# A residual convolution block on one core: dense weights passed input channel first as well, scaled during the depthwise steps, and both stages in one block

## What was changed

The weights are passed twice: as before (output channel first, now only for the sum of absolute values per output channel, which bounds the scale), and as `w3t` and `w1t`, prepared outside the kernel, with the input channel first. The scale per output channel then runs along the rows: two matmuls with a diagonal matrix write it to all partitions, and VectorE multiplies six pieces by it in steps 18 to 23. Transforms and the split into halves follow in steps 24 to 30, on GpSimd, ScalarE and VectorE. There are no weight transposes left. The loads stand in steps 2 to 6 and 11 to 17, the batch-norm values come as rows in step 1 and are turned by one transpose. Both stages stand in one block, each engine running its program of the second right behind that of the first. The first half image is loaded in step 30 and normalised on GpSimd, and ScalarE takes its first high halves within step 31.

```diff
+WT_SIZE = CT * 3 * C
+WLS = 32768.0
+W_ORDER = (0, 5, 1, 2, 3, 4)
...
-        depthwise(nc, sb, sem, bank, pair, mem, weights, consts, dw7, dwk, x3, vec_d, sc_d, dw_d, st_d)
-        dense(nc, sb, sem, bank, mem, x3, dw_d, st_d, out3)
+        first = depthwise(nc, root, sb, sem, bank, pair, mem, weights, consts, dw7, dwk, x3, vec_d, sc_d, dw_d, st_d)
+        second = dense(nc, root, sb, sem, bank, mem, x3, dw_d, st_d, out3)
+        block = root.enter_context(nc.Block())
+        @block.gpsimd
+        def _(pool):
+            first.pool(pool)
+        @block.sync
+        def _(sp):
+            first.sync(sp)
+            second.sync(sp)
...
+        @block.scalar
+        def _(act):
+            first.scalar(act, second.prepare_high)
+            second.scalar(act)
...
 # GpSimd
+            if is_step(n, 24):
+                pool.wait_ge(w_scaled, 6)
+                nc.gpsimd.tensor_scalar(wn[:, :, 0], wn[:, :, 0], 0.25, None, ALU.mult).then_inc(w_taps, 1)
+            if is_step(n, 25):
+                pool.wait_ge(w_scaled, 8)
+                nc.gpsimd.tensor_scalar(wn[:, :, 1], wn[:, :, 1], 1.0 / 6, None, ALU.mult).then_inc(w_taps, 1)
...
-            pool.wait_ge(w_full, W_GROUPS)
+        pool.wait_ge(t_full, CHUNKS * BLOCKS)
             for t in mem.xn:
                 nc.gpsimd.memset(t[:, 0:STEP_ROWS + 3:STEP_ROWS + 2, :], 0.0).then_inc(mem.pad_zero, 1)
                 nc.gpsimd.memset(t[:, 1:X_ROWS + 1, 0:WPAD:WPAD - 1], 0.0).then_inc(mem.pad_zero, 1)
+        pool.wait_ge(mem.first_loaded[0], 32)
+        for c in range(CT):
+            nc.gpsimd.tensor_scalar(mem.xn[c][:, 1:X_ROWS + 1, 1:W + 1], mem.X[0][:, c], mem.stp[0][:, c, 1:2],
+                                    mem.stp[0][:, c, 0:1], ALU.mult, ALU.add).then_inc(mem.xn_ready[c], 1)
...
 # SyncE
-            with nc.allow_non_contiguous_dma(reason="one value per channel"):
-                for i, bns in enumerate((bn1, bn2, bn3)):
-                    for j, a in enumerate(bns):
-                        sp.dma_start(pn[:, i, j, :], a.rearrange("(k p) -> p k", p=P)).then_inc(bn_loaded, 16)
...
-            sp.dma_start(ident[:], ident_d).then_inc(w_loaded, 16)
-            sp.dma_start(wn.rearrange("p k i t -> p k (i t)"),
-                         w3.rearrange("(k p) i y x -> p k (i y x)", p=P)).then_inc(w_loaded, 16)
-            sp.dma_start(wc, w1.rearrange("(k p) i y x -> p k (i y x)", p=P)).then_inc(w_loaded, 16)
...
+            if is_step(n, 1):
+                sp.dma_start(ident[:], ident_d).then_inc(ident_loaded, 16)
+                load_bn()
+            if 2 <= n < 7:
+                load_for_sums(n - 2)
+            if 11 <= n < 18:
+                load_weights(n - 11)
-                if is_step(n, CHUNKS - 1):
+            if is_step(n, CHUNKS - 2):
                     sp.wait_ge(xp_ready, CHUNKS * STRIPS)
                     for i in range(2):
                         sp.wait_ge(st_stored[i], 16 * CHUNKS // 2)
                     first_half(0)
+            if is_step(n, CHUNKS - 1):
+                sp.wait_ge(t_full, (CHUNKS - 1) * BLOCKS)
+                first_half(1)
             run(sp, step)
             store_out(CHUNKS - 1, 1)
-            sp.wait_ge(w_full, W_GROUPS)
-            first_half(1)
...
 # TensorE
-            def weights_group(g):
...
-                    for d in range(3):
-                        i = ci * 3 + d
-                        last = nc.tensor.transpose(T[g % 2][:, i * P:(i + 1) * P],
-                                                   wk[co][:, k, d, ci * P:(ci + 1) * P], ident[:])
-                last.then_inc(w_full, 1)
+        def weight_rows(n, i):
+            pe.wait_ge(w_diag, 2 * CT)
+            pe.wait_ge(q_var, n + 3)
+            for co in range(CT):
+                last = nc.tensor.matmul(GS[:, ROWS + co * P:ROWS + (co + 1) * P], ones, diag[:, i, co],
+                                        start=True, stop=True)
+            last.then_inc(w_rows, 1)
...
+        pe.wait_ge(w_low, KW)
+        pe.wait_ge(cv_free, CHUNKS * CC - 1)
...
 # ScalarE, in the steps
+                if n in (8, 9, 10) and c >= CC - 2:
+                    weight_sum((n - 8) * 2 + c - (CC - 2))
+                if is_step(n, 13) and c == CC - 1:
+                    weight_diagonals()
+                if is_step(n, 24) and c == CC - 1:
+                    weight_part()
+                if n in (CHUNKS - 6, CHUNKS - 5) and c == 5:
+                    weights_high(n - (CHUNKS - 6))
+                if n in (CHUNKS - 3, CHUNKS - 2) and c in (2, 4):
+                    weights_high((n - (CHUNKS - 3)) * 2 + 2 + (c - 2) // 2)
+                if is_step(n, CHUNKS - 1) and c in (3, 5):
+                    prepare_high(act, (c - 3) // 2)
...
 # VectorE, in the steps
-                if is_step(n, CHUNKS - 4):
-                    scale_weights(0, 2)
-                if is_step(n, CHUNKS - 3):
-                    scale_weights(1, 1)
-                    scale_weights(1, 2)
-                if is_step(n, CHUNKS - 2):
-                    for part in range(5):
-                        transform_weights(0, part)
...
+                    if 18 <= n < 24:
+                        scale_weights(n - 18)
+                    if n == 24:
+                        merge_weights()
+                    if n == 25:
+                        transform_weights(0)
+                    if n in (CHUNKS - 6, CHUNKS - 5):
+                        weights_low(n - (CHUNKS - 6))
+                    if n == CHUNKS - 4:
+                        transform_weights(1)
+                if n in (CHUNKS - 3, CHUNKS - 2):
+                    if c in (1, 3):
+                        transform_weights((n - (CHUNKS - 3)) * 2 + 2 + c // 2)
+                    if c in (5, 6):
+                        weights_low((n - (CHUNKS - 3)) * 2 + c - 3)
...
-            for g in range(KW, W_GROUPS):
-                weights_low(g)
-            dve.wait_ge(w_full, W_GROUPS)
-            dve.wait_ge(mem.first_loaded[0], 32)
-            for c in range(CT):
-                nc.vector.tensor_scalar(mem.xn[c][:, 1:X_ROWS + 1, 1:W + 1], mem.X[0][:, c], mem.stp[0][:, c, 1:2],
-                                        mem.stp[0][:, c, 0:1], ALU.mult, ALU.add).then_inc(mem.xn_ready[c], 1)
+        dve.wait_ge(w_low, KW)
...
 # host
+        "w3t": _np.transpose(inputs["L0_conv_w3"], (1, 2, 3, 0)).reshape(C, 9, C),
+        "w1t": _np.transpose(inputs["L0_conv_w1"], (1, 2, 3, 0)).reshape(C, C),
```

More of the change, by code:

```diff
@@ L114, in build @@
         mem.high = sb(root, "high", [P, HIGH_SIZE])
-        mem.wt, at = view(mem.low, 0, [CT, KW, 3, 2, C], F16)
-        mem.X = [view(mem.low, at, [CT, X_ROWS, W])[0], view(mem.mid, 0, [CT, X_ROWS, W])[0]]
+        mem.wt = [view(mem.low, W_ORDER.index(k) * WT_SIZE, [2, CT, 3, C], F16)[0] for k in range(KW)]
+        mem.X = [view(mem.low, KW * WT_SIZE, [CT, X_ROWS, W])[0], view(mem.mid, 0, [CT, X_ROWS, W])[0]]
         at, mem.xn = CT * X_ROWS * W, []
@@ new lines, in depthwise @@
+    stage = Stage()
+    gmat = sb(ctx, "gmat", [P, P])
+    perm = sb(ctx, "perm", [P, P])
+    Xa = [view(mem.low, q * HW, [HW])[0] for q in range(X_SLOTS)]
+    at, Xp = 0, []
+    for s in range(2):
+        t, at = view(mem.mid, at, [STRIPS * STRIP_SIZE])
+        Xp.append(t)
+    ws, _ = view(mem.mid, at, [CT, 3 * C])
+    ones, at = view(mem.mid, at, [P])
+    diag, at = view(mem.mid, at, [2, CT, P])
+    row, at = view(mem.mid, at, [2, C])
+    wt = mem.wt
+    at, Oc, D, S = 0, [], [], []
@@ new lines, in depthwise @@
+    for s in range(2):
+        t, at = view(mem.high, at, [CC, CELL])
+        Oc.append(t)
+    for s in range(2):
+        t, at = view(mem.high, at, [2, CC, BLOCKS, P], F16)
+        D.append(t)
+    for s in range(2):
+        t, at = view(mem.high, at, [CC // 2, 2, 2, BAND], F16)
+        S.append(t)
+    wo, _ = view(mem.high, at, [CT, C * 9])
+    wn, at = view(mem.high, at, [CT, 3, 3 * C])
+    wc, at = view(mem.high, at, [CT, C])
+    dwa, at = view(mem.high, 0, [2, K7 * K7])
+    dwb, at = view(mem.high, at, [2, K7 * K7])
@@ new lines, in depthwise @@
+    vec, at = view(mem.high, at, [2, BAND])
+    vech, _ = view(mem.high, at, [2, 2, BAND], F16)
+    dmax, dmin, dinv, dscale = (sb(ctx, n, [P, 2]) for n in ("dmax", "dmin", "dinv", "dscale"))
+    sc = [sb(ctx, f"sc{s}", [P, CC]) for s in range(2)]
+    tail = sb(ctx, "tail", [1, P], F16)
+    pn = sb(ctx, "pn", [P, 3, 4, CT])
+    bn_rows = sb(ctx, "bn_rows", [3 * 4 * CT, P])
+    sd, rs, rt, fold = (sb(ctx, n, [P, 3, CT]) for n in ("sd", "rs", "rt", "fold"))
+    wmax, wsum, winv = (sb(ctx, n, [P, CT]) for n in ("wmax", "wsum", "winv"))
@@ new lines, in depthwise @@
+    wfac = sb(ctx, "wfac", [P, 2, CT])
+    wabs = sb(ctx, "wabs", [P, 3, CT])
+    bn = [sb(ctx, f"bn{s}", [P, PIECES, 6]) for s in range(2)]
+    mv = sb(ctx, "mv", [P, 2])
+    dev = sb(ctx, "dev", [P, 2])
+    var, std = (sb(ctx, n, [P, 1]) for n in ("var", "std"))
+    newton = sb(ctx, "newton", [P, 3])
```

(289 more changed lines are left out.)

1379 lines of the change are left out of this document (571 added, 808 removed).

## The program it belongs to

```python
def gn(v, G=32, eps=1e-5):            # mean and variance of each image's groups of 8 channels
    g = v.reshape(B_, G, C_ // G, H_, W_)
    return ((g - mean(g)) / sqrt(var(g) + eps)).reshape(v.shape)

def bn(x, g, b, m, v):
    scale = g / sqrt(v + 1e-5)
    return x * scale[None, :, None, None] + (b - m * scale)[None, :, None, None]

xn  = gn(x)
rep = silu(bn(conv(xn, w3, 1), g1, b1, m1, v1) + bn(conv(xn, w1, 0), g2, b2, m2, v2))   # dense, 256 -> 256
y   = rep + conv(xn, dw7, 3, groups=256) + conv(xn, dwk, 3, groups=256)                 # depthwise 7x7
out = x + silu(bn(y, g3, b3, m3, v3))
```

## Baseline

| what | value |
|---|---|
| time, median of 3 runs | 1736.56 us (1736.15 to 1736.89) |
| profiled execution, its time / its span | 1737.24 us / 1735.5 us |
| TensorE matmul busy | 1646.3 us, 95% of the span |
| VectorE busy | 1548.7 us, 89% |
| ScalarE busy | 877.3 us, 51% |
| GpSimd busy | 170.1 us, 10% |
| granted TensorE clock, mean | 0.986 |
| read from / written to DRAM | 239.97 MB / 103.04 MB |

### Profiler output for the unedited kernel

One profiled execution on the slowest core, in us unless ns is written; L12 is line 12 of the kernel. 1 busy time (PEld: TensorE's weight loads), 2 busy tenths in 40 slices (PEclk: granted clock), 3 DMA queues, 4 the chain that ended last, 5 costly groups with the idle time before them and its releaser, 6 DMA issues.

```text
span 1735.5 us, 31707 instructions
## 1 busy us (share of the span) xinstructions
PE 1646.3 (95%) x13256; PEld 1139.4 (66%) x13256; DVE 1548.7 (89%) x2447; ACT 877.3 (51%) x943; POOL 170.1 (10%) x176
## 2 busy tenths in 40 slices
PE   4799999999965999999999999999999999999997
PEld 3799999999963555555555555555555555555554
DVE  6898888888889999999999999999999999999994
ACT  2567777777644454444444444444444444444432
POOL 2333333333300000000000000000000000000000
PEclk9999999999988999999999999999999999999999
DMA  8999999999845254454544554544545445545433
GB/s 207 260 266 284 295 293 299 309 284 293 224 135 188 106 194 150 171 213 161 186 170 150 203 192 160 196 150 168 210 167 181 175 150 197 198 155 201 150 131 130
DMA packets 135089, 345.07 MB, mean 199 GB/s; under 512 B 27810, under 2 KB 94114, under 8 KB 134690
## 3 DMA queue, kind: packets, MB, share of 16 engines
q1 hardware_dynamic: 134946, 343.05, 60.9%
HBM read 239.97 MB, written 103.04 MB: 198 GB/s over the span
## 4 chain that ended last, share of the span: by engine, by line
PE 67%; DVE 1%; issue 1%; ACT 0%; DVEq 0%
PE pair L989 34%; PE bank L989 33%; DVE high L1119 0%; DVE high L1215 0%; DVE high L1110 0%; DVE mid L1091 0%; DVE mid L1103 0%; ACT high L1070 0%; ACT high L1065 0%; DVE mid L1108 0%; DVE high L1098 0%; DVE high L1112 0%; DVE high L1211 0%; DVE mid L1093 0%; DVE high L1111 0%
## 5 line engine op out<-in xcount | busy, mean ns | idle before, releaser
L989 PE MATMUL bank<-high,low 128*128 128x392 f16 x3456 | 593.5, 331 | 18.9 <-DVE high L1119 15.0
L989 PE MATMUL pair<-high,low 128*128 128x392 f16 x3456 | 591.2, 331 | 5.0 <-issue 4.5
L989 PEld LDWEIGHTS bank<-high,low 128*128 128x128 f16 x3456 | 335.6, 97 | 268.9 <-issue 27.0
L989 PEld LDWEIGHTS pair<-high,low 128*128 128x128 f16 x3456 | 334.9, 97 | 253.6 <-issue 11.2
L438 PE MATMUL bank<-high 120*128 120x168 f16 (+3 forms) x4608 | 310.0, 221 | 9.4 <-DMA high<-band_vectors 6.7
L438 PEld LDWEIGHTS bank<-high 120*128 120x128 f16 (+1 forms) x4608 | 305.3, 98 | 12.4 <-DMA high<-band_vectors 6.8
L1030 ACT ACTIVATE high<-high,bias,scale 128x1568 f32<-128x1568 f32 x63 | 106.8, 1695 | 387.8 <-DVE high L1158 387.8
L623 DVE TENSOR_TENSOR high<-pair,high 120x1024 f16<-120x1024 f32 x192 | 234.3, 1221 | 45.1 <-ACT high L512 44.9
L512 ACT CAST high<-pair 120x1024 f16<-120x1024 f32 x192 | 194.1, 1011 | 142.8 <-PE pair L416 142.8
L416 PE MATMUL pair<-perm,mid 128*120 128x128 f32 (+1 forms) x1536 | 210.9, 281 | 14.4 <-DVE high L623 10.0
L1015 ACT CAST high<-high 128x1218 f16<-128x1218 f32 x128 | 154.6, 1207 | 85.6 <-DVE high L1112 53.6
(11 more groups left out here) (105 smaller groups left out, 1083.5 us busy)
## 6 DMA issues: line engine op xcount, KB each, us to landing
low<-in_x SPq DMA_DIRECT2D x64, 784.0 KB, 16.1
depthwise_out<-high SPq DMA_DIRECT2D x32, 1568.0 KB, 14.4
high<-depthwise_out SPq DMA_DIRECT2D x64, 784.0 KB, 7.4
high<-in_x SPq DMA_DIRECT2D x64, 784.0 KB, 8.8
out<-high SPq DMA_DIRECT2D x63, 784.0 KB, 4.3
high<-band_vectors SPq DMA_DIRECT2D x64, 450.0 KB, 9.6
low<-in_x SPq DMA_DIRECT2D x16, 1624.0 KB, 7.8
mid<-in_x SPq DMA_DIRECT2D x16, 1624.0 KB, 7.8
```

Source lines behind the costliest of these rows:

```text
L989: last = nc.tensor.matmul(acc, wt[:, ci, k, dx, zw, c * P:(c + 1) * P], U[h][:, zx, ci, k, :, dx:dx + W], start=(n == 0), stop=(n == 9 * C ...
```

## Expected

TensorE was taken to set the pace up to the change of stages, with dense keeping its pace. The sum was 1736.6 - 37 (change of stages) - 3 (weight passes) - 5 (loads) = 1691.6, so 1691 us, range 1678 to 1706.

## Timing with the edit

Run time went down by 1.7%.

The changed kernel takes 1710.6 us (median of four runs, 1702.6 to 1713.1) against 1736.6. The ratio over the runs is 0.983, 95% interval 0.981 to 0.985; the two medians alone give 0.985. A fourth execution of the kernel before took 9070.9 us, which no other run shows, and is left out of its median. The forecast was 1691 us, 1678 to 1706: the kernel is faster, as forecast, but by 26 us where 45 were counted, and outside the range. The profiled execution took 1709.7 us, with a span of 1707.9.

A forecast was written before the change was run, and what follows sets the result against it.

The forecast's parts named there:

- the change of stages: Between step 30's last transposes and dense: weight transposes and waits go, 3 us of chain stays, dense starts 37 us earlier.
- The start and the loads: Between 40 and 100 us, 13.7 us lost; weights now load later but twice, 5.2 MB instead of 2.6: 5 us back net.
- the early loss of 13.7 us: Between 40 and 100 us TensorE ran 643 matmuls instead of 834, while weights and batch-norm values came in.
- its way to a slower kernel: Full queues: 5.2 MB cost 18 us, VectorE passes delay transposes, first image stays late; about 1745 us, slower given 0.03.
- The weight passes of the last steps: Between 440 and 500 us VectorE's weight passes lost TensorE 7.3 us; new passes partly lie where statistics ended: 3 us back.

## Looking back

### Why the forecast had the direction and missed the size

The main cause of the outcome: the dense stage starts 27.4 us earlier (521.2 instead of 548.6 us) and takes as long as before (1186.7 and 1186.9 us). It starts earlier since 35.5 us went from the change of stages and 8.2 from the start, while the depthwise steps behind the start lost 16.3, of which 13.5 go back to the bytes of the weights, loaded twice on a queue that was already full.

**The change of stages, counted at 37 us: right, and 1.5 us too high.** The reading was that the wait for transformed weights (10.5 us), the twelve groups of weight transposes and the wait for the first image (15.0 us) go, and that about 3 us of the image's chain stay. From the last transposes of step 30 to the first dense matmul it was 53.2 us and is 17.7, with a wait of 3.0 for that chain. Two waits of 2.0 and 1.0 us inside the last step weren't counted. With the first image put back behind the last convolution it is 26.6: the image under the last step brings 8.9 us, and the rest of the change of stages, above all the missing weight transposes and the wait ahead of them, 26.6.

**The start and the loads, counted at 5 us back net: this is the step that failed.** It set what the later place of the weights saves early against what twice the bytes cost later, and took the difference as a gain, on the reading that the early loss of 13.7 us would go. The start did gain 8.2 us (5.2 to 8.7 in the runs of the changed kernel and its variants). But from step 2 to step 22 the steps lost 13.5. With the weights' bytes left out and all else kept, the kernel took 1697.2 us instead of 1710.6, and these steps took 285.0 us, against 299.4 in the changed kernel and 285.9 before. The queue had no room: from 200 to 400 us in the kernel before TensorE had no idle time and the DMA engines had a busy share of 1.02 at 295 GB/s, so neither had slack for more. So the net is 5.3 us lost, and the term is off by 10 us. The forecast had named the cost, 18 us for 5.2 MB, but only as its way to a slower kernel; it belonged in the sum. Its 5 us come out if the 13.7 us lost early are set against the 9 us of one pass of 2.6 MB; against the 18 us of both they would have been 4 us lost, close to what was measured.

The Trainium skill, "Perfetto Trace Analysis", section "Identifying the Most-Contended Engine", says that for DMA one should judge by HBM utilization and not by occupancy, and then find the DMA resource that binds. The Trainium skill, "DMA: Bandwidth & Descriptors", section "Specifications", puts the limit of a core at about 358 GB/s. An estimate by that figure is that 295 GB/s leave a sixth free. Here the measurement decides the other way: the DMA busy share of 1.01 to 1.02 was the right reading, as the mean rate stayed at 294 to 297 GB/s when more was asked of it and the time grew instead. Why this mix doesn't reach more was not tried.

**The weight passes of the last steps, counted at 3 us back: failed as well.** From step 22 to the last transposes it takes 130.3 us, 2.8 more than before. With VectorE's transforms and subtractions left out of steps 25 to 30 the kernel took 1702.1 us, 8.5 less, and this stretch 124.2. So the 3 us were there to be had (127.5 before), and the new passes cost 6.1. The argument was that the statistics have ended there in part, so VectorE has time. It has, on average (51.0 us busy of the 60 from 440 to 500); but it takes the transposed blocks out of two PSUM buffers in order, and a pass of 1.7 to 2.7 us between two of them stops TensorE at the next. The passes were spread over steps, not over the gaps in a step, and with two transforms and two subtractions in each the steps 29 and 30 took 1.7 and 3.6 us longer than without. The forecast also misplaced a row: the transforms of 0.96 us in the kernel before stand at 504.8 and 518.0 us, and in VectorE's queue from 440 to 500 us there are three reductions of 2.5 us each.

With the weights' bytes and these passes both left out, 1688.7 us were measured, 21.9 less, so these two causes cover the 19.6 us between the forecast and the measured time, and they don't overlap. That 1688.7 is near the forecast of 1691 is in part luck: the forecast did charge something for the bytes, and this kernel pays nothing for them.

### What to carry to other kernels

When work is moved into a stretch, ask for each resource that it uses whether that stretch has any of it left. In this kernel a DMA queue that was busy all the time charged for each of the two passes of loads in its own steps, 13.5 us together; the waits that showed it named a store of something else (19.6 us of ScalarE's) and another engine (7.4 us of TensorE's for VectorE, of which 1.3 were left without the bytes). And work that is spread over an engine's slack is only hidden if each piece fits between two of the instructions on which the bottleneck waits.

### What the runs showed that was not expected

The full queue showed at other transfers than the added ones: 19.6 us of ScalarE's waits were for a store of results and 4.9 of TensorE's for the load of band vectors, and no wait in the trace is for the weights themselves. And 12 loads of single 4-byte values, which in the traces hold the queue at 2 to 12 GB/s for some 4 us, cost nothing that could be measured: with them added to the changed kernel it took 1709.5 us instead of 1710.6, and its start, 1.7 us later, lies within the spread of the runs.
